# First graph layer: gather rows of x with the node type as a column, and compute embedding rows inside the first edge loop

## The chip, the cores and the metric

The kernel runs on one core of one Trainium2 chip. The metric is the device time of one execution in microseconds (us); less is better. The core has five engines with an instruction queue each: TensorE (PE, matrix products, with its weight loads shown as PEld), VectorE (DVE), ScalarE (ACT), GpSimd (POOL) and SyncE (SP, which here only issues DMA transfers). Each engine works through its own queue in order; engines wait for each other through semaphores. Here the order of every queue is written by hand.

## The reference, cut to what matters

Four graph layers run over 50000 nodes of 48 features and 50000 edges that are sorted by `dst`. After each one comes a residual sum and a layernorm. The change touches the first layer and what the second needs of node types:

```python
# layer 0: softmax of edge logits over each destination, weighted sum of source rows
ex = exp(logits - seg_max[dst]); a = ex / segment_sum(ex, dst)[dst]
x = layernorm(x + elu(segment_sum(x[src] * a[:, None], dst)))
# layer 1 (its roles of src and dst are the other way round), part of the gate of an edge
ei = emb[atom_z[src]]; ej = emb[atom_z[dst]]          # 119 types, 32 columns
adapt_logit = sum(ei * (ej @ adaptW.T), axis=-1)      # added to the gate
mj = node_mult[dst]
```

So layer 1 needs, for every edge, `emb[type of src]` (32 numbers, called the z rows here), and through its own gather by `dst` the row `(emb @ adaptW.T)[type]` (32 numbers, the u rows) and `node_mult` of the node.

## The kernel before

Edges and nodes lie in 128 partitions; T = 392 columns hold one edge (or node) per partition. Layer 0 has four stages.

1. **Setup** (lines 400 to 443 on SP, 1154 to 1266 on DVE). SP loads index and weight rows, then the whole of x into the tile `X` (L427, L428). PE turns index rows into columns, DVE computes gather indices, window positions and the softmax weight of every edge by scans. The weights go through DRAM (`alpha_d`, L439 to L443) and come back as `lcol`.
2. **Embedding loop**, 49 turns of 8 columns (`load_z`, `emb_oh`, `emb_mm`, `emb_out`, `store_z`). SP broadcasts 1024 node types to 119 partitions (L448). DVE compares them with the partition number, which gives a one-hot tile (L1273). PE multiplies it in f32 with the table EU = [emb, emb @ adaptW.T] (L947). ACT copies the product out of PSUM (L706, L707), DVE copies x rows and `node_mult` beside it, SP writes 80 columns (x and z) to the DRAM table `tab0` and 33 columns (u and `node_mult`) to `tab1` (L453, L454).
3. **Edge loop 0**, G = 98 groups of Q = 4 columns. POOL gathers four times 128 rows of `tab0` (L591). ACT multiplies them by the edge weight (`act.mul`, L742) and splits them into bf16 parts with DVE: hi (ACT, L746), rest (DVE, L1437), mid (ACT, L748), low (DVE, L1451). DVE makes one-hots of the destinations (`onehot0`, L1416) and adds the sums of the group before last to `ACC` (`combine0`, L1425). PE multiplies one-hots and parts (L981): 24, 36 or 48 products for a group, as the window of the sorted destinations is 2, 3 or 4 tiles wide (34, 34 and 30 groups). SP writes the z columns of the gathered rows to `srcemb` (L474) and zeros to the tables of layer 1 (L477). POOL starts when all of `tab0` is written; ACT and DVE start when DVE has cleared `ACC` (L1298), which the embedding loop uses as scratch.
4. **nodes0** (L1504 and on): elu, residual and layernorm of all nodes.

What lets the engines of edge loop 0 run ahead of each other is the distance of their waits: ACT waits only for the product of the group before last (`s_mm`, n - 1 at group n), and for the gathered rows.

```python
for n in range(G):                      # ACT, before
    ...
    act.copy(parts[:, :, 0, 0:H], rows).then_inc(s_hi, 1)
    act.wait_ge(s_rst, n + 1)
    act.copy(parts[:, :, 1, 0:H], rest).then_inc(s_mid, 1)
```

Of the kernel before, what the change touches and what calls it, by code (L numbers as in the profile page):

```python
# [5 lines left out]
I32 = mybir.dt.int32  # L6
# [6 lines left out]
P = 128  # L13
# [18 lines left out]
K0 = H + GE  # L32
# [99 lines left out]
def build(nc, x, src, dst, attr, ew, ew1, ntype, nvec, W1, b1, W2, b2, emb, adaptW, gamma, beta,  # L132
          L2W, L2b, L3W, L3b, L3g, L3be, out):
    ctx = ExitStack()
    with ctx:
# [10 lines left out]
        tab0 = dram("tab0", (P * T, K0))  # L146
# [7 lines left out]
        tab0v = tab0.rearrange("(p j) c -> p j c", p=P)  # L154
# [13 lines left out]
        gsrc = sb("gsrc", [P, T], I32)  # L168
        gdst = sb("gdst", [P, T], I32)
# [8 lines left out]
        pcol = sb("pcol", [P, 8])  # L178
        trash, halfpi, epsc, valid = (pcol[:, a:a + 1] for a in (0, 2, 3, 4))
# [26 lines left out]
        RI = ACC[:, 0:1024].bitcast(I32).rearrange("p (a b e) -> p a b e", a=2, b=4)  # L206
        RF = ACC[:, 1024:3584].rearrange("p (a b e) -> p a b e", a=5, b=4)
        zb = [ACC[0:NEL, 4096 + 1024 * s:5120 + 1024 * s].bitcast(I32) for s in range(2)]
        zoh = [ACC[0:NEL, 6144 + 1024 * s:7168 + 1024 * s] for s in range(2)]
        st0 = [ACC[:, 8192 + 640 * s:8832 + 640 * s].rearrange("p (t c) -> p t c", t=U) for s in range(2)]  # L210
        stu = [ACC[:, 9600 + 264 * s:9864 + 264 * s].rearrange("p (t c) -> p t c", t=U) for s in range(2)]


# [16 lines left out]
        def cut(n):  # L230
# [8 lines left out]
        oneh = sb("oneh", [P, SLOTS * Q, W * P], BF16)  # L239
# [4 lines left out]
        lrow = [cut(Q * P) for _ in range(2)]  # L244
        tmpc, tmpd, tmpi = drow[0][:, 0:T], drow[1][:, 0:T], lrow[0][:, 0:T].bitcast(I32)
# [3 lines left out]
        junk1 = cut(P)  # L249
        zero = cut(U * C1)  # L250
# [20 lines left out]
               for s in range(2)]  # L271
# [48 lines left out]
        s_zl = [sem(f"s_zl{s}") for s in range(2)]  # L320
        s_zo, s_zm, s_ze, s_zx = sem("s_zo"), sem("s_zm"), sem("s_ze"), sem("s_zx")
        s_zs = [sem(f"s_zs{s}") for s in range(2)]
# [60 lines left out]
        def _(sp):  # L383
# [18 lines left out]
            for a, arr in enumerate((dst, src, ew1.rearrange("e a -> (e a)"), ew, nvec)):  # L402
                to = RI[:, a] if a < 2 else RF[:, a]
# [4 lines left out]
            sp.wait_ge(s_pad, 2)  # L408
            nd = dst[0:T * (P - 1)].rearrange("(p e) -> p e", e=T)
# [17 lines left out]
            sp.dma_start(X[:, 0:FULL, :], x[0:FULL * P, :].rearrange("(j p) c -> p j c", p=P)).then_inc(s_x, 16)  # L427
            sp.dma_start(X[0:REST, FULL, :], x[FULL * P:N, :]).then_inc(s_x, 16)  # L428
# [16 lines left out]
            def load_z(m, s):  # L445
                n = min(U * P, N - U * P * (IT - 1)) if (not is_reg(m) and m == IT - 1) else U * P
                wait(sp, s_zo, m - 1)
                sp.dma_start(zb[s][:, 0:n], ntype[bass.ds(m * (U * P), n)].partition_broadcast(NEL)).then_inc(s_zl[s], 16)  # L448

            def store_z(m, s):  # L450
                sp.wait_ge(s_ze, m * 1 + 1)
                sp.wait_ge(s_zx, m * 1 + 1)
                sp.dma_start(tab0v[:, bass.ds(m * U, U), :], st0[s]).then_inc(s_zs[s], 16)  # L453
                sp.dma_start(tab1v[:, bass.ds(m * U, U), H:K1], stu[s]).then_inc(s_zs[s], 16)  # L454

            sp.wait_ge(s_pad, 2)
# [1383 lines left out]
```

## Time and profile before

| | us |
|---|---|
| median of 3 runs | 4426.76 (4426.09 to 4430.85) |
| the profiled execution | 4450.93 |
| its span, first to last instruction | 4449.2 |
| setup | 0 to 84 |
| embedding loop | 84 to 352 |
| clearing of `ACC` | 357 to 373 |
| edge loop 0, first weighting to first work of nodes0 | 372.95 to 888.37 |
| nodes0, then the edge loop of layer 1 | 888 to 1085, then to 2340 |
| the rest | 2340 to 4449 |

Times in the rows are us from the start of the span unless ns stands there. A line "A <- B" in a view of waits means that A stood idle until B. An engine's busy time in a stage says how much work it has there, not whether its work lies behind another engine's.

### The profile page before, as it was taken

Reading aid. Unit: us, or ns where it says so; the run is one execution under the profiler, and the core shown is the slowest. Engines: PE = TensorE matmul, PEld = TensorE weight load, DVE = VectorE, ACT = ScalarE, POOL = GpSimd, SP = SyncE. Lnnn points to the kernel's source line nnn. Section 1 sums busy time; section 2 is a strip of 40 time slices with the busy share of each in tenths; the row PEclk is TensorE's granted clock in tenths of the full one; section 3 lists DMA queues with packets and bytes.
Section 4 is the critical chain, followed back from the end, with each engine's and each line's share of the span. In section 5 each row is a group of like instructions: output and inputs, shape, how many; then the busy total and the mean of one; then the engine's idle time right before and its main releaser. Section 6 shows DMA issues by size and latency. Waiting matters only on the chain.

```text
span 4449.2 us, 60985 instructions
## 1 busy us (share of the span) xinstructions
PE 1975.1 (44%) x16447; PEld 1478.7 (33%) x16447; DVE 2327.6 (52%) x6829; ACT 826.4 (19%) x1849; POOL 2119.7 (48%) x1972
## 2 busy tenths in 40 slices
PE   2662233401555555555544442345656663345530
PEld 1662223301333333333322221234555552234310
DVE  4224445586333333333328998344567763445678
ACT  0112333354111111111112221000024340000021
POOL 0005777601888888888870001777710007777300
PEclk9999999999999999999997665555555555555665
DMA  6663444468333333333334331111100001111013
GB/s 143 181 181 103 120 126 124 119 46 60 55 54 52 55 54 54 54 52 54 55 50 148 140 140 61 30 30 30 30 25 34 37 37 31 30 30 30 15 31 55
DMA packets 477449, 306.23 MB, mean 69 GB/s; under 512 B 349791, under 2 KB 403413, under 8 KB 477340
## 3 DMA queue, kind: packets, MB, share of 16 engines
q1 hardware_dynamic: 370716, 233.60, 21.3%
q0 software_dynamic: 106624, 71.38, 12.6%
q8 instruction: 45, 0.74, 0.1%
q14 instruction: 64, 0.52, 0.0%
HBM read 176.66 MB, written 128.12 MB: 69 GB/s over the span
## 4 chain that ended last, share of the span: by engine, by line
DMA 26%; POOL 25%; issue 20%; DVE 17%; ACT 6%; PE 3%; SPq 1%; DVEq 1%; POOLq 0%; ACTq 0%
POOL A L591 16%; DMA A<-tab,gsrc 15%; POOL agg L662 8%; DMA agg<-ACC,idxs 7%; DMA ACC<-in_node_type_dram 3%; DVE A L1483 2%; DVE A L1486 2%; PE psum L947 1%; DVE A L1477 1%; DVE X L1494 1%; DVE A L1494 1%; ACT A L774 1%; PE psum L1113 1%; DVE A L1726 1%; DVE A L1709 1%
## 5 line engine op out<-in xcount | busy, mean ns | idle before, releaser
L591 POOL DMA_INDIRECT A<-tab,gsrc x1176 | 1120.0, 952 | 1589.6 <-DMA tab<-A 844.6
L662 POOL DMA_INDIRECT agg<-ACC,idxs x392 | 615.8, 1571 | 123.9 <-issue 108.3
L1065 PE MATMUL psum<-A,oneh 128*128 128x48 bf16 x6960 | 430.5, 213 | 296.0 <-DMA A<-tab,gsrc 249.2
L591 POOL DMA_INDIRECT A<-tab,gdst x392 | 381.7, 974 | 333.3 <-DMA tab<-X 214.1
L1670 DVE TENSOR_TENSOR ACC<-ACC,psum 128x98 f32 (+5 forms) x784 | 238.6, 304 | 432.6 <-PE psum L1065 346.8
L1065 PEld LDWEIGHTS psum<-A,oneh 128*128 128x128 bf16 x6960 | 343.8, 114 | 339.1 <-issue 199.5
L1018 PE MATMUL psum<-ACC 128*128 128x50 f32 x784 | 190.9, 421 | 488.7 <-DVEq L1585 488.7
L1018 PEld LDWEIGHTS psum<-ACC 128*128 128x128 f32 x784 | 174.6, 328 | 654.3 <-DVEq L1585 651.0
L981 PE MATMUL psum<-A,oneh 128*128 128x49 bf16 x3480 | 160.5, 218 | 376.1 <-DVE A L1451 376.1
L1062 PE MATMUL psum<-oneb,oneh 128*128 128x1 bf16 x1160 | 179.2, 174 | 307.4 <-DMA A<-tab,gsrc 216.3
L981 PEld LDWEIGHTS psum<-A,oneh 128*128 128x128 bf16 x3480 | 150.1, 119 | 386.5 <-DVE oneh L1416 382.6
L1575 DVE TENSOR_TENSOR ACC<-cols,A 128x4 f32<-128x4 f32 x98 | 16.2, 165 | 488.5 <-DMA A<-tab,gdst 488.5
L1659 DVE TENSOR_SCALAR oneh<-iota,relc 128x256 bf16<-128x256 f16 (+2 forms) x784 | 211.9, 338 | 107.1 <-DVE ACC L1670 103.8
L1046 PE MATMUL psum<-ACC,ident 128*128 128x350 f32 x448 | 167.6, 542 | 217.8 <-DMA ACC<-agg 217.8
L1062 PEld LDWEIGHTS psum<-oneb,oneh 128*128 128x128 bf16 x1160 | 132.8, 114 | 350.6 <-issue 175.1
L1085 PE MATMUL psum<-bd,oneh 97*128 97x96 f32 (+1 forms) x784 | 183.3, 428 | 107.5 <-ACT oneh L860 102.3
L1000 PE MATMUL psum<-ACC,wsm 40*48 40x512 f32 x196 | 187.1, 1057 | 74.3 <-ACT ACC L795 74.3
L947 PE MATMUL psum<-wsm,ACC 119*128 119x64 f32 x784 | 179.5, 424 | 90.0 <-DVE ACC L1273 89.1
L1085 PEld LDWEIGHTS psum<-bd,oneh 97*128 97x128 f32 (+1 forms) x784 | 171.1, 330 | 129.3 <-ACT oneh L860 123.6
L947 PEld LDWEIGHTS psum<-wsm,ACC 119*128 119x128 f32 x784 | 170.7, 330 | 98.6 <-DVE ACC L1273 55.4
L1046 PEld LDWEIGHTS psum<-ACC,ident 128*128 128x128 f32 x448 | 101.3, 230 | 283.7 <-issue 216.2
L995 PE MATMUL psum<-ident,ACC 128*40 128x128 f32 x392 | 100.0, 410 | 213.6 <-DMA A<-rows 207.9
(240 smaller groups left out, 3652.9 us busy)
## 6 DMA issues: line engine op xcount, KB each, us to landing
agg<-A SPq DMA_DIRECT2D x196, 200.0 KB
ACC<-agg SPq DMA_DIRECT2D x112, 350.0 KB, 5.2
A<-rows SPq DMA_DIRECT2D x98, 256.0 KB
ACC<-in_node_type_dram SPq DMA_DIRECT2D x48, 476.0 KB
A<-tab,gsrc POOLq DMA_INDIRECT x1176, 2.5
tab<-ACC SPq DMA_DIRECT2D x49, 320.0 KB, 4.3
tab<-A SPq DMA_DIRECT2D x28, 504.0 KB, 2.9
tab<-A SPq DMA_DIRECT2D x49, 288.0 KB, 2.0
```

The lines of the kernel that those rows point to most:

```text
L591: pool.indirect_dma_start(to(g * Q + k), None, table[:, :], bass.IndirectOffsetOnAxis(ap=index[:, i:i + 1], axis=0)).then_inc(s_ga[g * Q + ...
L662: pool.indirect_dma_start(aggs[k][:, :], bass.IndirectOffsetOnAxis(ap=idxs[:, g, k:k + 1], axis=0), osum[g][:, k, :], None, compute_op=ALU ...
L947: mm = pe.matmul(psum[:, s, k * 2 * GE:(k + 1) * 2 * GE], zoh[s][:, tile[k]], EU, start=True, stop=True)
L981: mm = pe.matmul(psum[:, 2 * g + k // 2, at:at + C0], oneh[:, (n % SLOTS) * Q + k, tile[w]], wpar[:, g * Q + k, b, 0:C0], start=b == 0, st ...
L1000: pe.matmul(psum[0:H, 2 + g, :], W1T, attT[g], start=True, stop=True).then_inc(s_hd, 1)
L1018: mm = pe.matmul(psum[:, 6 * (1 - h) + g, at:at + C1], eqm[g][:, k, :], msg[g][:, k, :], start=True, stop=True)
L1046: mm = pe.matmul(psum[:, 2 * s + h, 0:CH // 2 * C1], ident[:, :], aload[s][k][:, half], start=k == 0, stop=k == TABLES - 1)
L1062: pe.matmul(psum[:, 2 * g + k // 2, at + H:at + C0], oneh[:, g * Q + k, tile[w]], oneb[:, 0:1], start=True, stop=True)
L1065: mm = pe.matmul(psum[:, 2 * g + k // 2, at:at + H], oneh[:, g * Q + k, tile[w]], gatb[:, g * Q + k, b, :], start=b == 0, stop=b == PARTS - 1)
L1085: mm = pe.matmul(psum[:, bank, 2 * k * H:2 * (k + 1) * H], to[:, tile[k]], wgt, start=True, stop=True)
L1659: V.tensor_scalar(oneh[:, g * Q + k, 0:W * P], iota[:, 0:W * P], relc[:, bass.ds(i, 1)], None, ALU.is_equal).then_inc(s_oh2[layer], 1)
L1670: link(V.tensor_tensor(a, a, ps, ALU.add))
```

## The change

`tab0` becomes a table of 49 columns in the nodes' own order: 48 of x and the node type as a float. x is loaded for it by five DMAs on ACT's queue at the very start; DVE writes the type column; SP writes `tab0` in five large DMAs after the softmax weights. Gather indices are the plain `src` (`gnat`). `X` in its old layout is loaded a second time, in pieces, by SP inside edge loop 0.

The embedding loop is gone. For every group n of edge loop 0 there is now, twice (a = 0 for the types of the gathered source rows, a = 1 for the types of the nodes of these columns): four PE products that spread the four type columns over 119 partitions (`spread`), one DVE comparison of 119x512 from PSUM into a bf16 one-hot, twelve bf16 PE products with the three bf16 parts of EU (`rows_of`), and a copy out of PSUM on ACT (`rows_z`, `rows_u`). ACT also copies the gathered type column to `zcol`. SP writes the u rows to `tab1` and the z rows to `srcemb` per group.

```diff
-K0 = H + GE
+K0 = H + 1
+JN = 384
...
-        tab0 = dram("tab0", (P * T, K0))
+        tab0 = dram("tab0", (N, K0))
...
+            tabv = tab0[0:P * JN, :].rearrange("(p j) c -> p (j c)", p=P)
+            sp.wait_ge(s_zx, 1)
+            sp.wait_ge(s_xn[4], 16)
+            sp.dma_start(tab0[P * JN:N, :].rearrange("(p j) c -> p j c", p=TP), xt).then_inc(s_tabt, 16)
+            for q in range(4):
+                sp.wait_ge(s_xn[q], 16)
+                js = slice(q * (JN // 4) * K0, (q + 1) * (JN // 4) * K0)
+                sp.dma_start(tabv[:, js], xnf[:, js]).then_inc(s_tab, 16)
             def side0(it):
...
+                    sp.dma_start(X[:, js, :], x[it * U * P:(it + 1) * U * P, :].rearrange("(j p) c -> p j c", p=P)).then_inc(s_x, 16)
...
+                    sp.wait_ge(s_nv, n + 1)
+                    sp.dma_start(tab1v[:, n * Q:n * Q + Q, H:K1], stu[g]).then_inc(s_us[g], 16)
+                    sp.wait_ge(s_ev, n + 1)
+                    sp.dma_start(srcemb[:, n * (Q * GE):(n + 1) * (Q * GE)].rearrange("p (k c) -> p k c", k=Q),
+                                 est[g]).then_inc(s_vs[g], 16)
...
 # POOL
             pool.wait_ge(s_prep, 1)
-            pool.wait_ge(s_zs[0], 32 * (IT // 2 + 1))
-            pool.wait_ge(s_zs[1], 32 * (IT // 2))
+            pool.wait_ge(s_tab, 16 * 4)
+            pool.wait_ge(s_tabt, 16)
...
 # ACT
+            xn = x[0:P * JN, :].rearrange("(p j) c -> p j c", p=P)
+            act.dma_start(xt[:, :, 0:H], x[P * JN:N, :].rearrange("(p j) c -> p j c", p=TP)).then_inc(s_xn[4], 16)
+            for q in range(4):
+                js = slice(q * (JN // 4), (q + 1) * (JN // 4))
+                act.dma_start(XN[:, js, 0:H], xn[:, js, :]).then_inc(s_xn[q], 16)
...
-            for n in range(G):
+            for n in range(G + 2):
+                if n > 1:
+                    rows_z(n - 2)
+                if 0 < n <= G:
+                    rows_u(n - 1)
+                if n >= G:
+                    continue
...
+                act.copy(zcol[:, 0, n * Q:n * Q + Q], gat[:, g * Q:g * Q + Q, H]).then_inc(s_zc, 1)
...
 # PE
+            for n in range(G + 2):
+                if n < G:
+                    if n:
+                        pe.wait_ge(s_no, n)
+                    spread(5, 1, n, s_nb)
+                if 0 < n <= G:
+                    pe.wait_ge(s_zc, n)
+                    if n > 1:
+                        pe.wait_ge(s_zo, n - 1)
+                    spread(4, 0, n - 1, s_zb)
+                    pe.wait_ge(s_no, n)
...
+                    rows_of(7, zoh[1][(n - 1) % 2], 1, s_nm)
+                if n > 1:
+                    pe.wait_ge(s_zo, n - 1)
...
+                    rows_of(6, zoh[0][n % 2], 0, s_em)
+                if n >= G:
+                    continue
...
 # DVE
             dve.wait_ge(s_rowd, 64)
-            dve.wait_ge(s_zs[0], 32 * (IT // 2 + 1))
-            dve.wait_ge(s_zs[1], 32 * (IT // 2))
-            note(V.memset(ACC[:, :], 0.0))
-            sync()
+            dve.wait_ge(s_tabt, 16)
+            link(V.memset(ACC[:, :], 0.0))
             dve.sem_inc(s_acz)
...
                 if n < G:
+                    if n:
+                        onehot_z(n - 1)
+                    dve.wait_ge(s_nb, n + 1)
...
+                    V.tensor_scalar(zoh[1][n % 2], psum[0:NEL, 5, :], pcol[0:NEL, 6:7], None, ALU.is_equal).then_inc(s_no, 1)
                     dve.wait_ge(s_mid, n + 1)
                     V.tensor_tensor(parts[:, :, 2, 0:H], rest, parts[:, :, 1, 0:H], ALU.subtract).then_inc(s_par, 1)
```

The new helper functions read, shortened to their core:

```python
def spread(to, a, n, done):                       # PE, four products
    pe.matmul(psum[0:NEL, to, tile[k]], zcol[:, a, i:i + 1].to_broadcast([P, NEL]), identb[:, :], ...)
def rows_of(to, oh, a, done):                     # PE, twelve products
    pe.matmul(psum[:, to, k * GE:(k + 1) * GE], oh[:, tile[k]], embp[0:NEL, b, a * GE:(a + 1) * GE], ...)
def rows_z(n):                                    # ACT
    act.wait_ge(s_em, n + 1)
    act.copy(est[n % 2], psum[:, 6, 0:Q * GE]...).then_inc(s_ev, 1)
def rows_u(n):                                    # ACT
    act.wait_ge(s_nm, n + 1)
    act.copy(stu[n % 2][:, :, 0:GE], psum[:, 7, 0:Q * GE]...)
    act.copy(stu[n % 2][:, :, GE], mcol[:, n * Q:n * Q + Q]).then_inc(s_nv, 1)
def onehot_z(n):                                  # DVE
    dve.wait_ge(s_zb, n + 1)
    V.tensor_scalar(zoh[0][n % 2], psum[0:NEL, 4, :], pcol[0:NEL, 6:7], None, ALU.is_equal).then_inc(s_zo, 1)
```

ACT's queue in one group of edge loop 0, before: the four weightings wait for their gathered columns (`s_ga`), hi for the product of the group before last (`s_mm`), mid for DVE's rest (`s_rst`).

```order
L742 ACTIVATE A<-A,cols 128x48 [waits s_ga0]
L742 ACTIVATE A<-A,cols 128x48 [waits s_ga1]
L742 ACTIVATE A<-A,cols 128x48 [waits s_ga2]
L742 ACTIVATE A<-A,cols 128x48 [waits s_ga3]
L746 CAST A<-A 128x4x48 [waits s_mm,s_v]
L748 CAST A<-A 128x4x48 [waits s_rst]
```

The same queue in one group after (`s_em` and `s_nm` come from PE's `rows_of`; `s_vs0` and `s_us1` from SP's writes):

```order
L745 COPY A<-psum 128x128 [waits s_vs0,s_em]
L752 COPY A<-psum 128x4x32 [waits s_us1,s_nm]
L753 COPY A<-cols 128x4
L766 CAST zcol<-A 128x4 [waits s_ga2,s_ga3,s_ga1,s_ga0]
L768 ACTIVATE A<-A,cols 128x48 x4
L772 CAST A<-A 128x4x48 [waits s_mm,s_v]
L774 CAST A<-A 128x4x48 [waits s_rst]
```

Four instructions moved in ahead of the weightings of a group, and the first two wait for PE.

PE's queue between the main products (L1030) of two groups after; before, the main products (L981) of one group were followed at once by those of the next, with the same three waits `s_cmb`, `s_par`, `s_oh` at their head:

```order
L1030 MATMUL psum<-A 128x49 [waits s_cmb,s_par,s_oh]
L1030 MATMUL psum<-A 128x49 x23
L987 MATMUL psum<-identb,zcol 119x128 [waits s_no]
L987 MATMUL psum<-identb,zcol 119x128 x3
L987 MATMUL psum<-identb,zcol 119x128 [waits s_zo,s_zc]
L987 MATMUL psum<-identb,zcol 119x128 x3
L995 MATMUL psum<-embp,A 128x32 [waits s_nv,s_no]
L995 MATMUL psum<-embp,A 128x32 x11
L995 MATMUL psum<-embp,A 128x32 [waits s_ev,s_zo]
L995 MATMUL psum<-embp,A 128x32 x11
L1030 MATMUL psum<-A,oneh 128x49 [waits s_cmb,s_par,s_oh]
```

The 32 added products of a group stand behind the main products of the group before it, and those wait for `s_par`, the last step of DVE's turn.

DVE's queue at the end of one turn, before (`combine0` and `onehot0` in turn, then the low part, then the rest of the next group):

```order
L1425 TENSOR_TENSOR ACC<-ACC,psum 128x98
L1416 TENSOR_SCALAR oneh<-iota,relc 128x256
L1451 TENSOR_TENSOR A<-A 128x4x48 [waits s_dv,s_mid]
L89 ISA [waits s_dv]
L1405 TENSOR_LOAD base
L1437 TENSOR_TENSOR A<-A 128x192 [waits s_hi,s_par]
```

and after:

```order
L1474 TENSOR_TENSOR ACC<-ACC,psum 128x98
L1459 TENSOR_SCALAR A<-iota,relc 128x256
L1466 TENSOR_SCALAR A<-psum,pcol 119x512 [waits s_dv,s_em,s_zb]
L1504 TENSOR_SCALAR A<-psum,pcol 119x512 [waits s_nm,s_nb]
L1506 TENSOR_TENSOR A<-A 128x4x48 [waits s_mid]
L92 ISA [waits s_dv]
L1448 TENSOR_LOAD base
L1486 TENSOR_TENSOR A<-A 128x192 [waits s_hi,s_par]
```

Both comparisons stand ahead of the low part, whose semaphore `s_par` releases the main products.

## Rows read from the trace of the kernel before

**Rows 1.** Stages: us, busy time of each engine, granted TensorE clock, DMA share, GB/s.

```profile
84.00:352.00 268.00, 180.29 (x788) 171.34 (x788) 60.00 (x150) 33.64 (x100) 0.00 (x0) 1.00 0.63 174
372.00:900.00 528.00, 160.54 (x3480) 150.10 (x3480) 260.14 (x996) 197.59 (x598) 366.02 (x384) 1.00 0.46 120
...
2700.00:3400.00 700.00, 337.13 (x5065) 277.27 (x5064) 390.57 (x1096) 67.89 (x137) 373.18 (x392) 0.51 0.14 30
```

**Rows 2.** Timeline, POOL and ACT: first gather, first weighting (start us, us).

```profile
353.29 1.10 POOL L591 DMA_INDIRECT A<-tab,gsrc  x1 [349.81 <-DMA tab<-ACC]
...
372.95 1.02 ACT L742 ACTIVATE A<-A,cols 128x48 f32<-128x48 f32 x4 [24.00 <-DVEq L1300]
```

**Rows 3.** Timeline, POOL: one gather of 128 rows (start us, us).

```profile
444.39 0.95 POOL L591 DMA_INDIRECT A<-tab,gsrc  x1 [0.30 <-issue]
```

**Rows 4.** Waits from 380 to 880 us: total, times, longest.

```profile
PE psum L981 <- DVE A L1451: 344.1, 95, 7.7
ACT A L742 <- DMA A<-tab,gsrc: 262.4, 253, 3.0
DVE A L1437 <- ACT A L746: 257.0, 93, 6.5
```

**Rows 5.** Timeline, one group of two tiles: hi, rest, main products.

```profile
448.50 0.35 ACT L746 CAST A<-A 128x192 bf16<-128x192 f32 x1
448.96 0.36 DVE L1437 TENSOR_TENSOR A<-A 128x192 f32<-128x192 f32 x1 [5.29 <-ACT A L746]
...
451.29 1.16 PE L981 MATMUL psum<-A,oneh 128*128 128x49 bf16 x24 [6.37 <-DVE A L1451]
```

**Rows 6.** Timeline: groups of three and four tiles, last group, nodes0.

```profile
614.76 0.36 DVE L1437 TENSOR_TENSOR A<-A 128x192 f32<-128x192 f32 x1 [3.36 <-ACT A L746]
...
617.30 1.66 PE L981 MATMUL psum<-A,oneh 128*128 128x49 bf16 x36 [4.14 <-DVE A L1451]
...
874.41 0.36 DVE L1437 TENSOR_TENSOR A<-A 128x192 f32<-128x192 f32 x1 [3.51 <-ACT A L746]
...
877.27 2.16 PE L981 MATMUL psum<-A,oneh 128*128 128x49 bf16 x48 [4.11 <-DVE A L1451]
...
881.71 2.16 PE L981 MATMUL psum<-A,oneh 128*128 128x49 bf16 x48 [2.28 <-DVE A L1451]
...
888.37 0.93 DVE L1504 TENSOR_SCALAR A<-ACC 128x672 f32<-128x672 f32 x2 [1.61 <-issue]
```

**Rows 7.** Groups of instructions by line: busy us, mean ns, idle before.

```profile
L707 ACT COPY ACC<-psum 128x256 f32<-128x256 f32 x44 | 16.7, 379 | 0.0
L1425 DVE TENSOR_TENSOR ACC<-ACC,psum 128x98 f32 x120 | 30.7, 256 | 0.6 <-issue 0.5
L1425 DVE TENSOR_TENSOR ACC<-ACC,psum 128x196 f32 x120 | 42.1, 351 | 2.9 <-issue 0.8 <-DVE ACC L1425 0.8
L1416 DVE TENSOR_SCALAR oneh<-iota,relc 128x512 bf16<-128x512 f16 x120 | 46.0, 383 | 0.0
L1273 DVE TENSOR_SCALAR ACC<-ACC,pcol 119x1024 f32<-119x1024 int32 x43 | 32.4, 753 | 115.5 <-DMA ACC<-in_node_type_dram 108.3 <-PE psum L947 7.3
```

**Rows 8.** Timeline of the setup, SP's issues and PE's first product.

```profile
11.73 6.42 SPq L413 DMA_DIRECT2D ACC<-in_dst_dram  x1
28.93 45.04 SPq L428 DMA_DIRECT2D X<-in_x_dram  x1
31.96 0.24 PE L921 MATMUL psum<-ident,wsm 48*40 48x48 f32 x1 [31.96 <-DMA wsm<-in_L_gnn_beta_dram]
81.46 0.34 SPq L439 DMA_DIRECT2D alpha<-ACC  x1
83.37 0.37 SPq L442 DMA_DIRECT2D ACC<-alpha  x1
```

**Rows 9.** Stage 40 to 50 us; then GB/s in 40 slices of 2335 to 2700 us.

```profile
40.00:50.00 10.00, 2.01 (x3) 0.57 (x3) 7.23 (x21) 0.00 (x0) 0.00 (x0) 1.00 1.08 218
...
GB/s 241 203 112 1 93 334 0 72 356 0 49 369 10 27 361 40 4 362 61 0 335 92 0 327 101 0 307 120 0 285 143 0 260 167 0 241 186 0 226 203
```

More of the change, by code:

```diff
@@ L203, in build @@
         idxs = sb("idxs", [P, 2, Q], I32)
[L206 to L211, printed above, removed]
+        RI = ACC[:, 0:1536].bitcast(I32).rearrange("p (a b e) -> p a b e", a=3, b=4)
+        RF = ACC[:, 1536:4608].rearrange("p (a b e) -> p a b e", a=6, b=4)
+        XN = X[:, :, :].rearrange("p j c -> p (j c)").rearrange("p (j c) -> p j c", c=K0)
+        xt = ACC[0:TP, 8000:8392].rearrange("p (j c) -> p j c", c=K0)
+        zi = ACC[:, 8400:8784].bitcast(I32)
+        zt = ACC[0:TP, 8800:8808].bitcast(I32)
+        er = ACC[0:NEL, 8900:8964]
         SM = [ACC[:, 10240 + 400 * a:10640 + 400 * a] for a in range(14)]
@@ L249, in build, with hot @@
         junk1 = cut(P)
+        third = cut(Q * W * P // 2).bitcast(BF16).rearrange("p (k c) -> p k c", k=Q)
+        def hot(n, k):
+            return third[:, k] if n % SLOTS == 2 else oneh[:, (n % SLOTS) * Q + k]
         zero = cut(U * C1)
@@ L479, in _ @@
             sp.wait_ge(s_acz, 1)
+            sp.wait_ge(s_xp, 1)
             for k in range(TABLES):
                 sp.dma_start(aggs[k][P * T:P * T + P, :], zero[:, 0:C1]).then_inc(s_zero, 16)
-            with sp.Fori(0, IT) as it:
+            for it in range(IT):
                 side0(it)
@@ L637, in _ @@
                 for g in range(2):
-                    gathers(tab0, lambda k: gat[:, k, 0:K0], gsrc, it, g, lambda: free0(it, g))
+                    gathers(tab0, lambda k: gat[:, k, 0:K0], gnat, it, g, lambda: free0(it, g))
             residual(0, tab0)
             pool.wait_ge(s_t1, 16 * NC)
+            for g in range(2):
+                pool.wait_ge(s_us[g], 16 * IT)
             pool.wait_ge(s_zero, 16 * TABLES * (IT + 1))
@@ L930, in _ @@
             pe.wait_ge(s_rowf, 1)
-            for a in range(5):
+            for a in range(6):
                 for b in range(4):
@@ L940, in _ @@
             pe.transpose(psum[0:1, 7, 0:P], flagr[:, :], ident[:, :]).then_inc(s_bb, 1)
-            def emb_mm(m, s):
-                pe.wait_ge(s_zo, m * 1 + 1)
-                wait(pe, s_ze, m - 1)
-                for k in range(U):
-                    mm = pe.matmul(psum[:, s, k * 2 * GE:(k + 1) * 2 * GE], zoh[s][:, tile[k]], EU, start=True, stop=True)
-                mm.then_inc(s_zm, 1)
             for k in range(4):
@@ L968, in _ @@
             t.then_inc(s_at0, 1)
-            for n in range(G):
+            def spread(to, a, n, done):
+                for k in range(Q):
+                    i = n * Q + k
+                    mm = pe.matmul(psum[0:NEL, to, tile[k]], zcol[:, a, i:i + 1].to_broadcast([P, NEL]), identb[:, :],
+                                   start=True, stop=True)
+                mm.then_inc(done, 1)
+            def rows_of(to, oh, a, done):
+                for k in range(Q):
+                    for b in range(PARTS):
+                        mm = pe.matmul(psum[:, to, k * GE:(k + 1) * GE], oh[:, tile[k]], embp[0:NEL, b, a * GE:(a + 1) * GE],
+                                       start=b == 0, stop=b == PARTS - 1)
+                mm.then_inc(done, 1)
+            pe.wait_ge(s_eb, 1)
+            for n in range(G + 2):
[5 more added lines that the diff above has]
+                    pe.wait_ge(s_zc, n)
+                    if n > 1:
+                        pe.wait_ge(s_zo, n - 1)
+                    spread(4, 0, n - 1, s_zb)
+                    pe.wait_ge(s_no, n)
+                    if n > 1:
+                        pe.wait_ge(s_nv, n - 1)
+                    rows_of(7, zoh[1][(n - 1) % 2], 1, s_nm)
+                if n > 1:
+                    pe.wait_ge(s_zo, n - 1)
+                    if n > 2:
+                        pe.wait_ge(s_ev, n - 2)
+                    rows_of(6, zoh[0][n % 2], 0, s_em)
+                if n >= G:
+                    continue
                 g, w_ = n % 2, width(n)
@@ L1313, in link @@
                         dve.wait_ge(r_dv, mine.add(ins))
+                    if r == 0:
+                        for g in range(2):
+                            dve.wait_ge(s_vs[g], 16 * IT)
+                            dve.wait_ge(s_us[g], 16 * IT)
                     link(V.memset(rzero, 0.0))
```

171 lines of the change are left out of this document (75 added, 96 removed).

## The prediction, made before the run

> **What bounds the kernel now.** I read the stages first, then the waits inside edge loop 0, then single groups of that loop in the timeline. In the stages [rows 1] the embedding loop takes 268 us and edge loop 0 some 515 us; all that follows is untouched by the change. POOL's first gather waited 349.81 us for the last write of the table, and the first weighting came at 372.95, after `ACC` was cleared [rows 2]. In edge loop 0 a gather comes every 0.95 + 0.30 = 1.25 us [rows 3], so 5.0 us for a group. From 372.95 to the end of the last main products at 881.71 + 2.16 = 883.87 [rows 6] there are 510.9 us, or 5.21 for each of the 98 groups: POOL sets the pace. The others wait: ACT 262 us for gathers, DVE 257 us for ACT's hi, PE 344 us for DVE's low part [rows 4]. These three waits, hi to DVE and low to PE, are the links of a chain. One group runs down it in about 5 us, but the next group starts on ACT before PE has finished, so the chain's length costs nothing now.
>
> **The change part by part.**
>
> *The start.* Gone are the 268 us of the embedding loop. The setup stays, and PE's first product came at 31.96 [rows 8]. SP now issues three more index loads and two of types ahead of it, and x comes in at the same time through ACT's queue. The x transfer keeps the DMA engines full: share 1.08 at 218 GB/s, and its 50000 rows of 192 bytes, 9.6 MB, are 44 us at that rate [rows 9], as long as SP was held behind it (45.04) [rows 8]. An issue of SP already waits 6.42 us for its queue without x beside it [rows 8]. So the first product is late by 2 us (issue time alone) to some 25 us (all loads land only when x is in); I take 10, nearer to the low end, because the index loads are small. The Trainium skill ("DMA: Bandwidth & Descriptors", section "Issuing engines are not separate DMA queues") says that transfers from any issuing engine interleave on the same 16 DMA engines, and a second issuer saves only issue time; by that alone the delay would lie towards 25 us, no run here shows it yet, and the forecast would rise by 15 us. DVE's setup chain then grows by about 2.9 us (one more row of columns, plain indices, two type columns, four small copies of the embedding parts). The weights left at 81.46 and came back for loading 1.91 us later [rows 8]; now that is 81.46 + 10 + 2.9 + 1.9 = 96, and with the two loads issued the table writes begin at 97. They move 50000 rows of 196 bytes, 9.8 MB, in long pieces: 27 us at the best slice of the trace, 369 GB/s, 45 us at 218 [rows 9]. I take 30, nearer to the long-piece row, and 2 us to land: 129. Clearing `ACC` now lies under these writes. Four gathers, 5.0 us [rows 3], and 2 to land: the first group starts on ACT at 136 instead of 372.95, which is 237 us gained. Range of that: 12 us less to 15 us more delay.
>
> *The loop.* Per engine the added work looks small against 5.2 us: about 1.3 us on DVE, 1.5 on PE and 0.8 on ACT. But the order of the queues closes a ring. ACT at group n first copies rows that PE makes in its turn n (`rows_u(n-1)`, `rows_z(n-2)`), then weights the gathered rows and writes hi. DVE's turn n waits for that hi, and ends with the low part. PE's main products of n wait for the low part. PE's turn n + 1, which ACT needs to begin group n + 1, stands behind them in PE's queue. No link is one group older than the next, so the links of a turn add up, and nothing overlaps:
>
> - ACT, four instructions before the weighting: two copies of 128x128 from PSUM, two of 128x4. The nearest row is 379 ns for 128x256 [rows 7]; pipelined, I take 0.8 us together, bounds 0.5 and 4 x 0.379 = 1.5.
> - ACT, four weightings 1.02 [rows 2], 0.03 to hi, and hi to rest 448.96 - 448.50 = 0.46 [rows 5]: 1.51.
> - DVE, rest to main products, without the change: 451.29 - 448.96 = 2.33 [rows 5]; 2.54 and 2.86 for three and four tiles [rows 6].
> - DVE, two comparisons of 119x512 from PSUM. An operation from PSUM takes 256 ns at 98 columns and 351 at 196 [rows 7], so 0.97 ns a column, 0.66 at 512: I take 1.3 for both. Bounds: 2 x 0.383 = 0.77 from the 512-column row, 2 x 0.753 = 1.5 from L1273 [rows 7].
> - PE, main products 1.16 [rows 5], 1.66 and 2.16 [rows 6].
> - PE, 32 added products. From 24 to 48 products 1.00 us is added, so 0.042 each. The 24 of 32 columns: 1.0. The 8 of 128 columns: 0.042 to 0.042 x 128/49 = 0.109 each, I take 0.06. Together 1.5; bounds 1.3, and 2.2 with 0.3 for seven waits at their head.
> - PE's result to ACT: 0.15.
>
> The sum is 8.75 us for two tiles, 8.75 + 0.21 + 0.50 = 9.46 for three, 8.75 + 0.53 + 1.00 = 10.28 for four. With 34, 34 and 30 groups: 297.5 + 321.6 + 308.4 = 927.5, a mean of 9.46. With all low bounds a group is 1.03 less, with all high ones 1.6 more. The Trainium skill ("TensorE: Matmul & The Clock Gate", section "Wait — 56ns, not 53.3ns?") states some 62 ns of sequencer time for a small matmul when hardware decode is off; a burst of 24 would then take 1.49 us, and the row has 1.16, so the measured 42 ns decides; by the page the added products would cost 2.0 instead of 1.5, 49 us over the loop.
>
> POOL is no longer late in this ring: its four gathers of group n may start when group n - 2 is weighted, two turns or about 18 us ahead, and take 7. SP's larger share (x again, `tab1`, `srcemb`) has two turns as well. If that cover were gone, a late `srcemb` write would hold ACT, since `rows_z` waits for it ahead of everything; 0.8 MB of zeros and 0.2 MB of x at 218 GB/s are 4.6 us per two groups, well under 18.
>
> *The end.* After the last main products nodes0 began 4.5 us later [rows 6]. Now a comparison, twelve products, a copy and the last write of `srcemb` stand between: 3 us more.
>
> *Sum.* Main products end at 136 + 927.5 - 1.65 = 1062, nodes0 begins at 1062 + 4.5 + 3 = 1069 instead of 888.4: 181 us later. The profiled execution took 4450.93, the median is 24 us below it, and I put the same difference on both: 4632 profiled, **4608 us** for the median. The loop breaks even at (883.87 - 136 + 1.65 - 3) / 98 = 7.6 us a turn, below even the low bound (9.46 - 1.03 = 8.43).
>
> **The rivals.**
>
> *A: the work hides, and the kernel is faster.* For it: by sums, DVE has 260 us of 528 busy, ACT 198, PE 161 [rows 1], and with the additions none reaches POOL's 366. If copies and products of the previous groups find their way into the waits of [rows 4], the loop stays at 5.21 us a group, starts 237 us earlier and ends 3 later: 4427 - 237 + 3 = 4193. Against it: ACT's queue asks for PE's turn n before it weights group n, and a queue does not pass over a wait. It decides below 7.6 us a turn.
>
> *B: the table is not early.* The queue of SP, or index loads starved by x, puts the first group at about 185 instead of 136, so that the change does only part of what it says at the start. Then 4608 + 49 = 4657. For it: the full DMA engines of [rows 9]; against it: x is done by about 55 and nothing heavy stands between it and the table writes.
>
> *C: TensorE's clock falls in the loop.* Edge loop 0 had the full granted clock, 1.00 of 2.4 GHz, with PE idle 6.37 us between bursts [rows 5]; a later loop with more products had 0.51, that is 1.2 GHz [rows 1]. At that level the ring's 2.7 to 3.7 us of PE double, 3.1 on the mean: 4608 + 98 x 3.1 = 4912. The Trainium skill ("TensorE: Matmul & The Clock Gate", section "What's actually happening") says that the lower level is the default and that activity releases it; by that rule this ring, which leaves PE idle longer, would run slow, but the present loop with its idle gaps kept 1.00, so the trace speaks against it.
>
> **How the numbers follow.** The forecast, a serial ring of about 9.5 us, has 0.83; A 0.06; B 0.06; C 0.05. The forecast's own bounds are 4608 - 101 - 12 = 4495 and 4608 + 157 + 15 = 4780. The range 4500 to 4760 takes B in, leaves out A and C, and is cut a little at the ends, where all bounds would have to fall together. Faster by over 0.2% (9 us, about what a measurement of this kernel can tell from no change) is A and a remnant of the forecast with a shorter ring, 0.08; the same 0.02; slower 0.90.
>
> **What would show it.** Right: in edge loop 0 PE's first spread follows the main products at once, ACT's copy from PSUM waits for PE in every group, DVE's rest waits for hi, POOL's idle is put down to ACT; a turn takes 8.7 to 10.3 us, growing with the tiles; the first weighting comes at 125 to 150; all after nodes0 keeps its length. Wrong: POOL's gathers follow each other every 1.25 us, or ACT's copies find their semaphores set; then A. A clock near 0.5 in the loop is C, a first gather after 170 is B.

## The result, and the profile after

The changed kernel takes **4642.31 us** (4640.78 to 4643.28) where the kernel before took 4426.43 on the same chip: 1.0485 times as long, interval 1.0467 to 1.0503. The forecast was 4608, with a range of 4500 to 4760. Run a second time, on another chip, the same kernel took 4648.15 against 4444.72, 1.0454 [1.0437, 1.0472].

Where the 192 us of the profiled executions lie (span 4449.2 before, 4641.5 after), by the first work of nodes0 and the marks ahead of it (the medians differ by 216; the other 24 us are taken up further below):

| | before | after | shift | forecast |
|---|---|---|---|---|
| first group on ACT | 372.95 | 171.29 | −201.7 | −237 |
| from there to the end of the last main products | 510.9 | 902.6 | +391.7 | +414.9 |
| from there to nodes0 | 4.5 | 6.1 | +1.6 | +3 |
| nodes0 begins | 888.37 | 1080.03 | +191.7 | +181 |
| from nodes0 to the end | 3560.8 | 3561.5 | +0.7 | 0 |

So the first part of the change gives 202 us and the loop takes 392 back. The views of waits say where. Over the loop of the kernel after (190 to 1070 us; columns: who waited for whom, us in total, times, longest):

```profile
ACT A L745 <- PE psum L995: 618.3, 95, 7.6
...
PE psum L1030 <- DVE A L1506: 577.4, 95, 6.6
DVE A L1486 <- ACT A L772: 507.9, 95, 5.9
POOL A L602 <- ACT A L768: 423.1, 93, 5.6
```

Against [rows 4], ACT's 262 us of waiting for gathers are gone. Its copy out of PSUM (L745) now waits for PE in every group, PE's main products (L1030) for DVE in every group, DVE's rest (L1486) for ACT. Three engines wait for each other in a circle, and POOL, which set the pace before, waits for ACT's weighting (L768). One turn of the circle, in the timeline of the kernel after (start us, us, engine, line; the bracket is the idle time before and what ended it), a group of two tiles:

```profile
236.20 0.27 ACT L745 COPY A<-psum 128x128 f32<-128x128 f32 x1 [5.72 <-PE psum L995]
236.71 1.01 ACT L768 ACTIVATE A<-A,cols 128x48 f32<-128x48 f32 x4
...
237.75 0.35 ACT L772 CAST A<-A 128x192 bf16<-128x192 f32 x1
...
238.21 0.36 DVE L1486 TENSOR_TENSOR A<-A 128x192 f32<-128x192 f32 x1 [4.86 <-ACT A L772]
...
240.15 0.75 DVE L1466 TENSOR_SCALAR A<-psum,pcol 119x512 bf16<-119x512 f32 x1
...
240.81 0.74 DVE L1504 TENSOR_SCALAR A<-psum,pcol 119x512 bf16<-119x512 f32 x1
241.47 0.35 DVE L1506 TENSOR_TENSOR A<-A 128x192 bf16<-128x192 f32 x1
...
241.92 1.16 PE L1030 MATMUL psum<-A 128*128 128x49 bf16 x24 [5.76 <-DVE A L1506]
...
242.90 1.09 PE L987 MATMUL psum<-identb,zcol 128*119 128x128 bf16 x8
...
243.78 0.85 PE L995 MATMUL psum<-embp,A 119*128 119x32 bf16 x24
244.67 0.27 ACT L745 COPY A<-psum 128x128 f32<-128x128 f32 x1 [5.72 <-PE psum L995]
```

Read from top to bottom, each row begins when the one above lets it, and the last row is the first one again: 244.67 − 236.20 = 8.47 us. On ACT, DVE and PE nothing of the next group lies beside it. Groups of three and four tiles, in the same view, begin 9.28 and 10.10 us apart:

```profile
577.82 0.27 ACT L745 COPY A<-psum 128x128 f32<-128x128 f32 x1 [6.52 <-PE psum L995]
...
587.10 0.27 ACT L745 COPY A<-psum 128x128 f32<-128x128 f32 x1 [6.52 <-PE psum L995]
...
1005.05 0.27 ACT L745 COPY A<-psum 128x128 f32<-128x128 f32 x1 [7.34 <-PE psum L995]
...
1015.15 0.27 ACT L745 COPY A<-psum 128x128 f32<-128x128 f32 x1 [7.35 <-PE psum L995]
```

The start, too, in the timeline of the kernel after. ACTq and SPq are the issues of DMAs, and their second column is how long the issue held the engine:

```profile
2.18 51.86 ACTq L717 DMA_DIRECT2D X<-in_x_dram  x4
...
10.19 8.17 SPq L429 DMA_DIRECT2D ACC<-in_dst_dram  x1
18.40 15.99 SPq L430 DMA_DIRECT2D ACC<-in_dst_dram  x1
...
36.03 17.18 SPq L432 DMA_DIRECT2D ACC<-in_dst_dram  x1
...
55.87 12.80 SPq L436 DMA_DIRECT2D ACC<-in_edge_weight_dram  x1
...
79.87 0.24 PE L947 MATMUL psum<-ident,wsm 48*40 48x48 f32 x1 [79.87 <-DMA wsm<-in_L_gnn_beta_dram]
...
132.62 0.35 SPq L456 DMA_DIRECT2D alpha<-ACC  x1
...
164.10 1.16 POOL L602 DMA_INDIRECT A<-tab,gnat  x1 [160.28 <-DMA tab<-X]
...
171.29 0.20 ACT L766 CAST zcol<-A 128x4 bf16<-128x4 f32 x1 [37.16 <-DMA A<-tab,gnat]
```

PE's first product is 48 us later than in [rows 8], because SP stands at small loads of index and weight rows, at three of them above all, while x comes in through ACT's queue. That is the largest of the places where the forecast was off.

### The profile page after: what moved, and what is told of

The parts are those of the page before. It is cut to its first block, busy times and chain, and to the rows that moved or that the text cites. A ratio compares the mean times of both kernels' runs of the same rounds, so it can differ in the third digit from the quotient of the medians.

```text
span 4641.5 us, 65054 instructions
## 1 busy us (share of the span) xinstructions
PE 1944.5 (42%) x18803; PEld 1460.9 (31%) x18803; DVE 2405.6 (52%) x6884; ACT 822.8 (18%) x2143; POOL 2120.4 (46%) x1973
## 3 DMA queue, kind: packets, MB, share of 16 engines
q0 software_dynamic: 106624, 65.15, 10.7%
## 4 chain that ended last, share of the span: by engine, by line
DVE 23%; DMA 22%; POOL 20%; issue 14%; ACT 9%; PE 8%; DVEq 2%; SPq 2%; POOLq 0%; ACTq 0%
POOL A L602 13%; DMA agg<-ACC,idxs 10%; DMA A<-tab,gsrc 10%; POOL agg L674 7%; DVE ACC L1474 3%; PE psum L1030 3%; ACT A L768 2%; PE psum L987 2%; DVE A L1539 2%; DVE A L1542 2%; DVE A L1504 1%; PE psum L995 1%; DVE A L1533 1%; DVE X L1550 1%; DVE A L1550 1%
## 5 line engine op out<-in xcount | busy, mean ns | idle before, releaser
L602 POOL DMA_INDIRECT A<-tab,gsrc x784 | 743.9, 949 | 1091.8 <-DMA tab<-A 845.3
L602 POOL DMA_INDIRECT A<-tab,gnat x392 | 370.9, 946 | 677.4 <-ACT A L768 426.0
L1114 PEld LDWEIGHTS psum<-A,oneh 128*128 128x128 bf16 x6960 | 343.7, 114 | 337.9 <-issue 188.3
L1486 DVE TENSOR_TENSOR A<-A 128x192 f32<-128x192 f32 x98 | 35.1, 358 | 525.6 <-ACT A L772 525.6
L1030 PE MATMUL psum<-A,oneh 128*128 128x49 bf16 x2340 | 108.0, 218 | 430.6 <-DVE A L1506 430.6
L1030 PEld LDWEIGHTS psum<-A,oneh 128*128 128x128 bf16 x2340 | 100.9, 119 | 435.9 <-issue 399.4
L1057 PE MATMUL psum<-wsm,ACC 49*128 49x48 f32 x784 | 190.4, 415 | 0.8 <-ACT ACC L823 0.8
```

The lines of the kernel that those rows point to most:

```text
L602: pool.indirect_dma_start(to(g * Q + k), None, table[:, :], bass.IndirectOffsetOnAxis(ap=index[:, i:i + 1], axis=0)).then_inc(s_ga[g * Q + ...
L1030: mm = pe.matmul(psum[:, 2 * g + k // 2, at:at + C0], hot(n, k)[:, tile[w]], wpar[:, g * Q + k, b, 0:C0], start=b == 0, stop=b == PARTS - 1)
L1057: mm = pe.matmul(psum[:, 4 + g, k * H:(k + 1) * H], hid[g][:, tile[k]], W2T, start=True, stop=True)
L1114: mm = pe.matmul(psum[:, 2 * g + k // 2, at:at + H], oneh[:, g * Q + k, tile[w]], gatb[:, g * Q + k, b, :], start=b == 0, stop=b == PARTS - 1)
```

## The experiments

Two theories of the loop: the **ring** (ACT asks for the embedding rows ahead of the weighting, so that the turns of ACT, DVE and PE add up), against **work** (the products, comparisons and copies added are simply too much, or TensorE's lower clock makes them so). And for the start: x **delays** the loads of the setup, or it doesn't. The runs e1 to e4 stood beside a kernel before of 4445.92 us, the others beside one of 4444.72. Differences in us are against the change as run again there, 4648.15.

**The change once more**, with no edit, so that the others have a reference on their chip.

> The changed kernel itself, unaltered, so that the runs beside it have their comparison on the same chip: 1.0485 of the kernel before by the first measurement.

Measured: 4648.15 us, ratio 1.0454 [1.0437, 1.0472].

**The copies behind the weighting.** ACT does all that it did, the copies of the embedding rows only stand behind the group's mid part instead of ahead of the weighting:

```diff
 for n in range(G + 2):
-    if n > 1:
+    if n >= G:
         rows_z(n - 2)
-    if 0 < n <= G:
-        rows_u(n - 1)
-    if n >= G:
+        if n == G:
+            rows_u(n - 1)
         continue
     ...
     act.copy(parts[:, :, 1, 0:H], rest).then_inc(s_mid, 1)
+    if n > 1:
+        rows_z(n - 2)
+    if n > 0:
+        rows_u(n - 1)
```

> The changed kernel, with ACT's two row copies of a turn (rows_z, rows_u) moved from ahead of the weightings to behind the mid part of the same turn; all work is kept. Theory (a serial ring through ACT, DVE and PE sets 9.2 us a group): ACT no longer needs PE's turn before it weights a group, the ring spans two groups, and the loop falls back to about POOL's pace of 5.0 to 5.5 us a group, 360 to 400 us less: 4240 to 4290 us. Rival (the added work itself, one engine's or the transfers', sets the pace): the loop keeps about 9 us a group and the time stays over 4580 us.

Measured: 4249.71 us, 0.9559 [0.9543, 0.9575] of the kernel before; 398 us less than the change. The first weighting comes at 171.58, as before the edit, and nodes0 at 684.71:

```profile
684.71 0.93 DVE L1563 TENSOR_SCALAR A<-ACC 128x672 f32<-128x672 f32 x2 [2.79 <-DMA srcemb<-A]
```

That is 513 us for 98 groups, 5.2 each, the pace of POOL in [rows 3]. The waits of that kernel from 190 to 660 us:

```profile
...
ACT A L745 <- PE psum L998: 107.4, 63, 3.1
POOL A L602 <- issue: 92.7, 303, 0.6
...
POOL A L602 <- ACT A L767: 18.0, 27, 1.5
```

POOL hardly waits for ACT any more (18 us instead of 423); nearly all of its waits are the 0.3 us between two gathers. The groups of two, three and four tiles now all begin 5.1 to 5.2 us apart. The work is the same to the instruction. So the 392 us that the loop lost were order, and not work.

**One group older.** The copies stay ahead of the weighting, but fetch the rows of one group earlier:

```diff
-for n in range(G + 2):
-    if n > 1:
-        rows_z(n - 2)
-    if 0 < n <= G:
-        rows_u(n - 1)
+for n in range(G + 3):
+    if n > 2:
+        rows_z(n - 3)
+    if 1 < n <= G + 1:
+        rows_u(n - 2)
```

> The changed kernel, with ACT's row copies where they are, ahead of the weightings, but for rows one group older: rows_u(n-2) and rows_z(n-3) in turn n. ACT then asks for PE's turn n-1 instead of n. Theory (what counts is that a link reaches back by one more group, not where the copies stand): the loop goes to 5.0 to 5.6 us a group as with the copies behind the mid part, 4250 to 4290 us. Rival (four more instructions ahead of hi are the cost): at most 4 x 0.2 us a group or 80 us would be gained by moving them away, and leaving them there gains nothing: over 4600 us.

Measured: 4251.45 us, 0.9564 [0.9548, 0.9580], the same as with the copies behind. What matters is thus not the place in ACT's queue as such, but that ACT's turn asks only for a product that PE makes a whole turn earlier. ACT's wait for PE falls from 618.3 us in 95 waits to this (waits, 190 to 660 us):

```profile
ACT A L745 <- PE psum L995: 114.2, 66, 3.1
```

**One comparison more, in the ring.** DVE compares the spread types of the nodes a second time, into a tile that nobody reads:

```diff
+note(V.tensor_scalar(zab, psum[0:NEL, 5, :], pcol[0:NEL, 6:7], None, ALU.is_equal))
 V.tensor_scalar(zoh[1][n % 2], psum[0:NEL, 5, :], pcol[0:NEL, 6:7], None, ALU.is_equal).then_inc(s_no, 1)
```

> The changed kernel with one comparison of 119x512 from PSUM more in every group on DVE, into a tile that nobody reads, ahead of the comparison of the nodes' types. Theory (serial ring): the whole of its 0.66 to 0.75 us is added to each of 98 groups, 64 to 75 us more: about 4710 us. Rival (another engine or the transfers set the pace and DVE has idle time of over 4 us a group to hide it): under 15 us more, 4640 to 4657 us.

Measured: 4712.89 us, 1.0602 [1.0585, 1.0620]; 64.7 us more than the change. In its timeline the two comparisons begin 0.65 us apart:

```profile
237.10 0.74 DVE L1504 TENSOR_SCALAR A<-psum,pcol 119x512 bf16<-119x512 f32 x1
237.75 0.74 DVE L1505 TENSOR_SCALAR A<-psum,pcol 119x512 bf16<-119x512 f32 x1
```

98 x 0.65 = 64: the whole of it shows in the time, although DVE is idle for more than half of the loop (in the changed kernel it is busy for 382.5 of the 908.7 us).

**The same comparison, with the ring open.** The two edits above together:

```diff
-    if n > 1:
-        rows_z(n - 2)
...
+    if n > 1:
+        rows_z(n - 2)
...
+note(V.tensor_scalar(zab, psum[0:NEL, 5, :], pcol[0:NEL, 6:7], None, ALU.is_equal))
```

> The kernel with the row copies behind the mid part (4250 us), and one comparison of 119x512 from PSUM more per group on DVE, into a tile that nobody reads. In the changed kernel the same addition made the stretch from first weighting to nodes0 1145 - 171 = 974 us instead of 909, 65 us more. Theory (a serial ring there, POOL's pace here): most of it is hidden, under 25 us more, 4250 to 4275 us. Rival (DVE's time goes into the loop whatever the order): 60 to 70 us more, 4310 to 4320 us.

Measured: 4261.34 us, 0.9585 [0.9569, 0.9601]; 11.6 us more than with the copies behind alone. The same instruction costs 0.66 us a group in the ring and 0.12 outside it. It is not free there. In the traces nodes0 begins at 692.29 instead of 684.71, with the first group on ACT at 171.43 and 171.47, so 7.6 of the 11.6 us lie in the loop. Nearly all of them fall on the groups of four tiles: these begin 5.39 us apart on the mean instead of 5.13, while those of two and three tiles stay at 5.14 to 5.18 in both runs. The other 4 us lie behind nodes0, which the edit does not touch; the two runs were on different chips.

**x later.** ACT issues the loads of x only when the small loads of the setup are in and PE has begun to turn them:

```diff
+act.wait_ge(s_tp, 1)
 act.dma_start(xt[:, :, 0:H], x[P * JN:N, :]...).then_inc(s_xn[4], 16)
```

> The changed kernel, with one wait ahead of ACT's loads of x: they start only when PE has done its first transposes, which need the index and weight loads. Theory (the index loads that use few DMA engines starve beside x, and that makes the first weighting come at 171 us instead of the 136 forecast): PE's first product comes at 34 to 37 us, the first weighting at 120 to 130, total 40 to 50 us less: about 4595 us. Rival (the longer setup is issue time and DVE's added steps, which the order of the loads does not change): less than 10 us gained, or a loss if x is now late: 4635 to 4660 us.

Measured: 4611.66 us, 1.0372 [1.0355, 1.0390]; 36.5 us less than the change, where 40 to 50 were expected; the first weighting comes at 134.94, and not at 120 to 130. Its timeline holds the same loads of SP, then PE's first product, ACT's issue of x and ACT's Exp, then POOL's first gather:

```profile
9.84 0.37 SPq L429 DMA_DIRECT2D ACC<-in_dst_dram  x1
10.25 2.81 SPq L430 DMA_DIRECT2D ACC<-in_dst_dram  x1
...
13.39 6.71 SPq L432 DMA_DIRECT2D ACC<-in_dst_dram  x1
...
20.75 2.86 SPq L436 DMA_DIRECT2D ACC<-in_edge_weight_dram  x1
...
34.18 0.24 PE L948 MATMUL psum<-ident,wsm 48*40 48x48 f32 x1 [34.18 <-DMA wsm<-in_L_gnn_beta_dram]
...
36.57 43.38 ACTq L718 DMA_DIRECT2D X<-in_x_dram  x4
...
81.28 0.53 ACT L720 ACTIVATE ACC<-ACC 128x392 f32<-128x392 f32 x1
81.84 0.97 DVE L1292 TENSOR_TENSOR_SCAN ACC<-ACC 128x392 f32<-128x392 f32 x1 [9.68 <-ACT ACC L720]
...
127.80 1.16 POOL L602 DMA_INDIRECT A<-tab,gnat  x1 [123.97 <-DMA tab<-X]
```

Without x beside them the last three of these loads hold SP for 12.4 us instead of 46.0, and L429 for 0.4 instead of 8.2; that is 41.4 of the 45.7 us by which PE begins earlier. It begins at 34.18, 2.2 us later than before the change. The delay was x. That the 45.7 us at PE become 36.3 at the first gather has its reason in the rows, too: issuing x holds ACT until 79.95, and DVE's next scan waits for the Exp behind it, 9.68 us in its bracket.

**Both**, the copies behind and x later:

```diff
+act.wait_ge(s_tp, 1)
...
-    if n > 1:
-        rows_z(n - 2)
...
+    if n > 1:
+        rows_z(n - 2)
```

> Both edits of the two runs before. If ring and late start are independent the gains add: about 4200 to 4250 us, below the kernel before. If the shorter loop is then held by transfers that the late x has pushed into it, or by gathers, the sum of the two gains is not reached by more than 20 us.

Measured: 4214.80 us, 0.9480 [0.9464, 0.9496]. 433 us less than the change, where the two alone give 398 + 36.5 = 435: start and loop are separate terms.

**x on SP's queue.** With the copies behind; x is issued by SP, behind the loads of the setup, so that neither these loads nor ACT's Exp stand behind it:

```diff
 # SP, behind the loads of the parameter vectors
+sp.dma_start(xt[:, :, 0:H], x[P * JN:N, :]...).then_inc(s_xn[4], 16)
+for q in range(4):
+    sp.dma_start(XN[:, js, 0:H], xn[:, js, :]).then_inc(s_xn[q], 16)
 # ACT
-act.dma_start(xt[:, :, 0:H], ...)
-for q in range(4): ...
```

> The kernel with the row copies behind the mid part, and the loads of x issued by SP behind the weights' loads instead of by ACT. With x behind the weights but on ACT's queue (the run with both edits) ACT was held issuing until 79.98 us and its Exp came at 81.28. Theory (ACT's held queue kept DVE's scans waiting some 10 us): the first weighting comes at about 124 us instead of 134, the time is 8 to 12 us less than with both edits: 4203 to 4208 us. Rival (something else, as the table writes, sets the start): within 3 us of 4215.

Measured: **4207.91 us** (4206.1 to 4211.83), 0.9465 [0.9449, 0.9481] of the kernel before, the fastest of all. Against "both" it is 6.9 us, a little under the 8 to 12 expected. (The 79.98 and 81.28 of the expectation are those of "x later" alone; with both they are 79.56 and 80.86.) The timeline shows the Exp 9.4 us earlier than with both, and the first gather 7.0 us earlier (126.93 with both):

```profile
71.44 0.53 ACT L719 ACTIVATE ACC<-ACC 128x392 f32<-128x392 f32 x1 [69.34 <-DVE ACC L1319]
...
119.97 1.15 POOL L607 DMA_INDIRECT A<-tab,gnat  x1 [116.15 <-DMA tab<-X]
...
643.37 0.93 DVE L1563 TENSOR_SCALAR A<-ACC 128x672 f32<-128x672 f32 x2 [3.07 <-DMA srcemb<-A]
```

The 2 us between are SP's: it is held by issuing x until 73.63 and by the next load until 86.06, so that it sends out the weights at 88.07, only 7.5 us earlier than with both (95.61).

## Why the prediction was right, and where it was off

**The ring: right.** It was read from the order of the queues. The turns came at 8.47, 9.28 and 10.10 us against 8.75, 9.46 and 10.28 (the shortest a little under the 8.7 named as a sign). The signs of the order came as named: PE's spread follows the main products, ACT's copy waits for PE, DVE's rest for hi, and POOL for ACT. The first weighting, at 171.39, missed its 125 to 150. That it is the ring and not the amount of work is shown three times: the same instructions in another order (two ways) take the loop to 5.2 us a group, and an instruction put into the ring costs its full length. The break-even of 7.6 us a turn lies between the two, with the kernel slower above and faster below it.

**The links of a turn**, for two tiles, by starts in the rows of the turn above:

| link | forecast | measured |
|---|---|---|
| ACT's copies ahead of the weighting | 0.8 (0.5 to 1.5) | 236.71 − 236.20 = 0.51 |
| weighting, hi, to DVE's rest | 1.51 | 1.50 |
| DVE, rest to main products, with two comparisons | 2.33 + 1.3 = 3.63 | 241.92 − 238.21 = 3.71 |
| main products | 1.16 | 242.90 − 241.92 = 0.98 |
| added products, and the way to ACT | 1.5 + 0.15 | 244.67 − 242.90 = 1.77 |

ACT's copies came out at their lower bound: they begin 0.10 to 0.16 us apart. The taken value went wrong by sizing them toward the 379 ns that a single copy is busy, in an engine that starts the next one before. The two comparisons took 1.32, as taken from the slope of [rows 7]. PE's part is right in the sum, 2.75 against 2.81, and the added products are wrong in their parts. The eight of 128 columns take 0.110 each, the forecast's upper bound of 0.109 and not the 0.06 taken; the 24 of 32 columns at most 0.85 / 24 = 0.035, less than the 0.042 taken, which was of 49 columns. By the 62 ns of sequencer time that the Trainium skill gives for a small matmul with hardware decode off ("TensorE: Matmul & The Clock Gate", section "Wait — 56ns, not 53.3ns?") these 24 would have taken an estimated 1.49; the trace shows 0.85, so that bound did not hold here. Over the loop all this is 9.21 us a group instead of 9.46, 23 us less.

**The start: mis-sized, beyond its bound.** The step that failed is "So the first product is late by 2 us (issue time alone) to some 25 us (all loads land only when x is in); I take 10, nearer to the low end, because the index loads are small". It was late by 79.87 − 31.96 = 47.9. Being small spared the loads nothing: each of them stands beside a transfer of 9.6 MB, SP cannot issue the next one meanwhile, and the last one is held until 55.87 + 12.80 = 68.7. So the worst case came about, and its size was wrong as well, because x is not in by about 55, as rival B has it. ACT has issued the last of x at 54.0, but the DMA engines stay full until 66 to 68 us. They mostly move 187 to 204 GB/s instead of the 218 taken, and they are nearly idle in two breaks, at 36 to 38 and at 52 to 54 (columns: us, busy of PE, PEld, DVE, ACT, POOL, granted clock, share of the 16 DMA engines, GB/s):

```profile
36.00:38.00 2.00, 0.00 (x0) 0.00 (x0) 0.00 (x0) 0.00 (x0) 0.00 (x0) 1.00 0.09 25
...
64.00:66.00 2.00, 0.00 (x0) 0.00 (x0) 0.00 (x0) 0.00 (x0) 0.00 (x0) 1.00 1.06 193
```

The remaining small loads then take SP and PE another 11.2 us. The Trainium skill ("DMA: Bandwidth & Descriptors", section "Issuing engines are not separate DMA queues") says that transfers of all issuers run on the same 16 engines and interleave; the forecast named it as the reason for the high end. The trace agrees, with a delay above that end. The rest of the start was near: DVE's chain from the first product to the weights takes 132.62 − 79.87 = 52.75 against 49.5 before (2.9 us more forecast, without a row behind it, 3.25 measured), and the table takes 28.7 us from its first issue at 135.43 to the first gather (forecast 32). All in all the first group is on ACT 35 us later than forecast, where the bound was 15.

**The end**: 6.1 us from the last main products to nodes0 against 7.5. The three errors, +35.3 − 23.2 − 1.4, leave 10.7 of the 34 us by which the median missed. The other 23.7 are the step "the median is 24 us below it, and I put the same difference on both": the profiled execution of the kernel after took 4643.28, 1 us off the median. That of the kernel before, 4450.93, is none of the four behind its median (4425.51 to 4430.85), and on the two other chips that kernel took 4445.92 and 4444.72. So the 24 us were rather that execution's than the kernel's; no run settles it. That the late start and the short turns cancelled by two thirds is luck, and not part of the argument.

**Rival A** (hidden, faster, 4193) did not come about in the order as changed, for the reason given against it: ACT's queue doesn't pass over a wait. Its price was near, though. With the copies behind the weighting, or one group older, the kernel takes 4250 with the late start, and with the copies behind and x on SP's queue 4208, 237 us less than the kernel before on that chip; A had 234 less.

**Rival B** (first group at 185, 4657) came to 35 of its 49 us. The start named for it was a first gather after 170; it was 164.1, and the mechanism was B's, loads that x holds up.

**Rival C** (TensorE's clock, 4912): its sign appeared, its price did not. In the row of the granted clock (40 slices of the span, tenths of 2.4 GHz) the kernel before and the kernel after differ from the fifth slice on, at 464 us:

```profile
PEclk9999999999999999999997665555555555555665
```

```profile
PEclk9999655655555555555555666555555555555675
```

and in two stretches of the kernel after, inside the loop (us, busy of PE, PEld, DVE, ACT, POOL, then the granted clock):

```profile
440.00:460.00 20.00, 5.84 (x128) 5.57 (x124) 7.82 (x27) 6.48 (x30) 8.33 (x9) 1.00 0.34 82
500.00:520.00 20.00, 7.72 (x168) 7.59 (x169) 7.88 (x25) 4.45 (x20) 8.15 (x9) 0.50 0.32 77
```

So the clock fell to its lower level of 1.2 GHz in the middle of the loop, while PE worked in short bursts and stood idle some 6 us between them. The bursts did not get longer, as PE's part of a four-tile turn shows at the lower level:

```profile
1001.31 2.16 PE L1030 MATMUL psum<-A,oneh 128*128 128x49 bf16 x48 [6.38 <-DVE A L1506]
...
1003.29 1.09 PE L987 MATMUL psum<-identb,zcol 128*119 128x128 bf16 x8
...
1004.17 0.85 PE L995 MATMUL psum<-embp,A 119*128 119x32 bf16 x24
```

The spreads and the row products begin 0.88 us apart here and 0.88 at 242.90, with 1.00 granted; the 48 main products take 2.16 as in [rows 6]. Behind the loop it is the same. From nodes0 to the end the two kernels take 3560.8 and 3561.5 us, and in the same stretch of the two, the first of the kernel before and the second of the kernel after, PE is as long busy at either level:

```profile
1085.00:2300.00 1215.00, 653.04 (x2132) 410.83 (x2132) 418.00 (x2030) 171.72 (x389) 974.17 (x768) 1.00 0.39 54
```

```profile
1277.00:2492.00 1215.00, 651.52 (x2130) 410.64 (x2130) 419.43 (x2030) 170.30 (x388) 977.84 (x766) 0.50 0.36 54
```

The step that failed in C is "At that level the ring's 2.7 to 3.7 us of PE double": the price was the ratio of the two levels, and no row showed it. "A clock near 0.5 in the loop is C" was no sign to tell by. Nor did the 1.00 of the present loop, which the prediction held against C, carry over to the changed one.

**What stays open.** Why PE's work keeps its pace when the granted clock falls was not tried. Each product has a weight load of its own (the eight loads of the spreads are busy for 0.93 us together), so the loads may set the pace of a burst; nothing here separates the two. Nor was it tried what it is in the small loads that x delays: the runs show that x does it, and by how much. The Trainium skill ("DMA: Bandwidth & Descriptors", section "Why a DMA increments its semaphore by 16 and not by 1") says that a transfer over 127 partitions goes through a single DMA engine, as the index loads ahead of L430 and L436 would. The trace fits that. With x later, while SP stands at L432, the share of the 16 engines is 0.07, about one engine, at 26 GB/s, and the load ahead of L430, 127 x 392 x 4 bytes or 199 KB, is some 8 us at that rate. The profile does not name the engines of a load:

```profile
14.00:16.00 2.00, 0.00 (x0) 0.00 (x0) 0.00 (x0) 0.00 (x0) 0.00 (x0) 1.00 0.07 26
```

Writing the table ahead of the weights was not tried either.

## What to carry to other kernels

When work is added to a pipeline of engines, list for each engine whether what it waits for in turn n was made in turn n or a turn earlier; if all links around a circle are of the same turn, their lengths add up, however idle each engine looks. Then one group of distance, which here cost no buffer, can be worth more than shortening a link: 398 us against some 65 for a whole comparison. And put a bulk load behind the small loads that start the chain: here a second queue did not keep it out of their way.

## What was not expected of the hardware

- 9.6 MB on ACT's queue held SP at its small loads far beyond their own length: 15.99, 17.18 and 12.80 us of issue instead of 2.81, 6.71 and 2.86.
- Issuing four DMAs of x held ACT itself for 43 to 52 us. Where x came later, ACT's Exp stood behind that and came 9 to 10 us later than when SP issued x (80.86 and 81.28 against 71.44).
- Bursts of products kept their durations to 0.01 us when the granted clock fell from 1.00 to 0.50: eight products of 128 columns took 0.110 us each at either level. The 3561 us behind the loop kept their length, too, with 1.00 granted over much of them before and 0.50 after.
